# Graph attention with target chunks of 1280 in two passes of two heads, adjacency kept in SBUF

### Which function is being tuned?

```python
# x (8192, 128) f32, adj (8192, 8192) of 0.0 and 1.0, 4 heads of 32 features
h_prime = (x @ weight.T).reshape(n, heads, f_out)
alpha_src = jnp.sum(h_prime * att_src, axis=-1)
alpha_dst = jnp.sum(h_prime * att_dst, axis=-1)
C = alpha_src[None, :, :] + alpha_dst[:, None, :]
adj_t = adj_matrix.T[..., None]
tau = adj_t * jnp.exp(jnp.maximum(0.2 * C, C))
tau_sum = jnp.sum(tau, axis=1, keepdims=True)
att_weights = tau / tau_sum
z = jnp.einsum('mnh,nhf->mhf', adj_t * att_weights, h_prime)
gat = z.reshape(n, heads * f_out) + bias
out = layernorm(x + gat)        # over the last axis, eps 1e-5
```

### What does the change do?

Chunks become one of 768, five of 1280 and one of 1024 targets. Each chunk is done in two passes of two heads; the order of the halves alternates, so that the second pass of a chunk and the first of the next use the same two heads. The adjacency of a chunk stays in SBUF (all 64 tiles) for both passes. The value table holds two heads only; both halves are stored to DRAM once, and reloaded in eight pieces for every second pass from chunk 1 on. A matmul of adjacency has 132 columns and serves both heads; blocks 8 and 9 of a 1280 chunk lie in the spare columns of the first four banks, and need one adjacency matmul of 66 columns for each head. In 8 of 32 groups, from chunk 1 on, both heads use flat masks: four matmuls of 66 columns. The sums leave PSUM by pairs of blocks: ScalarE copies the low parts, VectorE adds the high parts to them from PSUM. The bias enters as one more matmul (one row of ones) for each projection tile.

```diff
     NG = NT // G
-    MB = 6
+    HP = 2
+    MB = 10
     MC = MB * P
-    BLOCKS = [MB] * (NT // MB)
-    if NT % MB:
-        BLOCKS.append(NT % MB)
+    FIRST = 6
+    BLOCKS = [FIRST] + [MB] * ((NT - FIRST) // MB)
+    BLOCKS.append(NT - sum(BLOCKS))
...
-    LAST = NCH - 1
+    NPS = NCH * (H // HP)
+    LAST = NPS - 1
+    BANKS = 8
+    assert H == 2 * HP and BLOCKS[-1] == BANKS
...
+    RX = 4
+    EARLY = 4
+    FIRST_PARTS = [(0, 2), (2, 4), (4, 8)] + [(t, t + 8) for t in range(8, NT, 8)]
+    PARTS = sorted([(a // G, 0, a, b) for a, b in FIRST_PARTS] +
+                   [(a // G + 10, 1, a, a + 8) for a in range(0, NT, 8)])
...
+    vals_dram = nc.dram_tensor("vals_dram", (2, P, NT * HP * VT), FP16, kind="Internal").ap()
+    def chunk(k):
+        return k // 2
+    def half_of(k):
+        return (k % 2) ^ (chunk(k) % 2)
+    def start_of(c):
+        return sum(BLOCKS[:c])
+    def blocks_of(k):
+        return BLOCKS[chunk(k)]
+    def width(k):
+        return P * blocks_of(k)
...
     def head_place(j, h):
-        if h < SIDE:
+        if j < BANKS:
             return j, h * VA
-        return MB + j // SIDE, j % SIDE * VA
...
-    def split(c, g):
-        return 0 < c < LAST and g % 2 == 1
+        return HP * (j - BANKS) + h, HP * VA
+    def pairs(k):
+        nb = blocks_of(k)
+        out = []
+        for a in range(0, min(nb, BANKS), 2):
+            extra = BANKS + a // 2
+            out.append((slice(a, a + 2), extra if extra < nb else None))
+        return out
+    def pairs_before(k):
+        return sum(len(pairs(i)) for i in range(k))
+    SIDES = [slice(0, BANKS // 2), slice(BANKS // 2, BANKS)]
+    RZ = 2
+    def split(k, g):
+        return k >= 2 and g % 4 == 1
     def splits_before(i):
-        return sum(split(k // NG, k % NG) for k in range(i))
-    def dve_share(c, g):
-        if c == 0:
-            return 8 if g < EARLY else 3
-        if c == LAST:
-            return 4 if g % 3 else 3
-        return 4 if g in (0, 2, 4, 7, 13, 17, 22, 24, 28, 30) else 3
+        return sum(split(n // NG, n % NG) for n in range(i))
+    def dve_share(k, g):
+        if k == 0:
+            return 4 if g < EARLY else 1
+        if g % 2 or g == 4:
+            return 2 if k % 2 and g == 21 else 1
+        return 1 if k % 2 == 0 and g in (8, 14, 16) else 2
...
+        masks_raw = sb("masks_raw", [P, RING * HP * G * MC // 4], F32)
+        masks = masks_raw[:].bitcast(FP8).rearrange("p (r h t m) -> p r h t m", r=RING, h=HP, t=G)
+        masks16 = masks_raw[:].bitcast(U16).rearrange("p (r h t m) -> p r h t m", r=RING, h=HP, t=G)
+        flat_raw = sb("flat", [P, RZ * HP * G * MC // 4], F32)
+        flat = flat_raw[:].bitcast(FP8).rearrange("p (r h t m) -> p r h t m", r=RZ, h=HP, t=G)
+        flat16 = flat_raw[:].bitcast(U16).rearrange("p (r h t m) -> p r h t m", r=RZ, h=HP, t=G)
...
+        adj_raw = sb("adj8", [P, NT, MC // 4], F32)
+        adj8 = adj_raw[:].rearrange("p t m -> p (t m)").bitcast(FP8).rearrange("p (t m) -> p t m", t=NT)
+        adj16 = adj_raw[:].rearrange("p t m -> p (t m)").bitcast(U16).rearrange("p (t m) -> p t m", t=NT)
...
+        feat = adj_raw[:, :, FIRST * P // 4:FIRST * P // 4 + F]
+        drow_raw = sb("drow", [P, 2, HP * MC], F32)
+        stage_raw = sb("stage", [P, MB * HP * 2 * W], F32)
+        stage = stage_raw[:].rearrange("p (j h s w) -> p j h s w", h=HP, s=2, w=W)
+        x_res = sb("x_res", [P, MB, F], F32)
...
+            def load_scores(k):
+                hs = slice(half_of(k) * HP, half_of(k) * HP + HP)
+                b = start_of(chunk(k))
+                src = scratch[hs, b * P:b * P + width(k)].rearrange("(a h) m -> a h m", a=1)
+                sp.dma_start(scores_row(k), src.to_broadcast([P, HP, width(k)])).then_inc(drow_loaded[k % 2], 16)
...
+            sp.wait_ge(flat_w_ready, 1)
             load_scores(1)
             load_x(0)
-            load_x(1)
-            for c in range(NCH):
-                if c + 2 < NCH:
-                    sp.wait_ge(act_masks, NG * (c + 1))
-                    sp.wait_ge(dve_masks, NG * (c + 1))
-                    load_scores(c + 2)
...
-                if c < LAST:
+            for r, (_, s, a, b) in enumerate(PARTS):
+                sp.wait_ge(vals_ready, r + 1)
+                sp.dma_start(vals_dram[s][:, value_columns(a, b)], vals16[:, value_columns(a, b)]).then_inc(
+                    vals_stored, 16)
+                sp.wait_ge(vals_stored, 16 * (r + 1))
+            for k in range(NPS):
+                if k >= 2 and k % 2 == 0:
+                    for q in range(NG // RX):
+                        cols = value_columns(q * RX * G, (q + 1) * RX * G)
+                        sp.wait_ge(slot_free, NG * k + RX * (q + 1))
+                        sp.dma_start(vals16[:, cols], vals_dram[half_of(k + 1)][:, cols]).then_inc(
+                            vals_loaded[q], 16)
+                    c = chunk(k) - 1
                     sp.wait_ge(out_ready, c + 1)
-                    sp.dma_start(out_b[:, target_blocks(c)], x_res[:, c % 2, 0:BLOCKS[c]]).then_inc(out_stored, 16)
-                    if c + 2 < NCH:
-                        sp.wait_ge(out_stored, 16 * (c + 1))
-                        load_x(c + 2)
-            for s, js in enumerate(sides(LAST)):
+                    sp.dma_start(out_b[:, target_blocks(c)], x_res[:, 0:BLOCKS[c]]).then_inc(out_stored, 16)
+                    sp.wait_ge(out_stored, 16 * (c + 1))
+                    load_x(c + 1)
...
+            def load_adj(c, u):
+                b = start_of(c)
+                pool.dma_start(adj8[:, u * UNIT * G:(u + 1) * UNIT * G, 0:P * BLOCKS[c]],
+                               adj_u[u][:, :, b * P:(b + BLOCKS[c]) * P]).then_inc(adj_loaded[u], 16)
...
+                load_adj(0, u)
+            pool.wait_ge(products_ready, 2 * NP)
+            for c in range(1, NCH):
+                for u in range(UPC):
+                    pool.wait_ge(slot_free, NG * (2 * c - 1) + 3 * u + UNIT)
+                    load_adj(c, u)
+                inverse_std(c - 1, slice(0, BLOCKS[c - 1]))
...
-                i = NG * c + g
+            def compare(k, g):
+                i = NG * k + g
                 if g == 0:
-                    act.wait_ge(drow_loaded[c % 2], 16 * (c // 2 + 1))
+                    act.wait_ge(drow_loaded[k % 2], 16 * (k // 2 + 1))
                 if i >= RING:
                     act.wait_ge(slot_free, i - RING + 1)
-                d = scores_row(c)
-                for h, t in compares(c, g)[1]:
+                d = scores_row(k)
+                for h, t in compares(k, g)[1]:
                     n = g * G + t
-                    last = nc.scalar.activation(masks[:, i % RING, h, t, 0:P * BLOCKS[c]], d[:, h], ACT.Sigmoid,
-                                                scale=STEEP, bias=s_steep[:, n, h:h + 1], saturate=False)
+                    hh = half_of(k) * HP + h
+                    last = nc.scalar.activation(masks[:, i % RING, h, t, 0:width(k)], d[:, h], ACT.Sigmoid,
+                                                scale=STEEP, bias=s_steep[:, n, hh:hh + 1], saturate=False)
                 last.then_inc(act_masks, 1)
...
+            def copy_lows(k, n):
+                js, extra = pairs(k)[n]
+                act.wait_ge(*sums_complete(k, n))
+                last = nc.scalar.activation(stage[:, js].rearrange("p j h s w -> p j (h s) w"),
+                                            halves(js)[:, :, :, 1], ACT.Copy, scale=1.0 / LO)
+                if extra is not None:
+                    last = nc.scalar.activation(stage[:, extra], extra_halves(js)[:, :, :, 1], ACT.Copy,
+                                                scale=1.0 / LO)
+                last.then_inc(lows_out, 1)
...
+            for i in range(EARLY, NG * NPS):
+                compare(i // NG, i % NG)
+                for r in range(3, NP - 1):
+                    if PARTS[r][0] == i:
+                        high_parts(r + 1)
+                if i >= NG and i % NG == 3:
+                    k = i // NG - 1
+                    if k:
+                        act.wait_ge(y_ready, k)
+                    for n in range(len(pairs(k))):
+                        copy_lows(k, n)
...
+            def group_adj(i):
+                g = i % NG
+                m16 = width(i // NG) // 2
+                return adj16[:, g * G:(g + 1) * G, 0:m16].unsqueeze(1).to_broadcast([P, HP, G, m16])
             def and_adj(i):
-                u = i // UNIT
-                m16 = P * BLOCKS[i // NG] // 2
-                dve.wait_ge(adj_loaded[u % AU], 16 * (u // AU + 1))
+                g = i % NG
+                dve.wait_ge(adj_loaded[g // UNIT], 16 * (chunk(i // NG) + 1))
                 dve.wait_ge(act_masks, i + 1)
                 dve.wait_ge(dve_masks, i + 1)
-                m = masks16[:, i % RING, :, :, 0:m16]
-                a = adj16[:, u % AU, i % UNIT, :, 0:m16].unsqueeze(1).to_broadcast([P, H, G, m16])
```

(160 more changed lines are left out.)

377 lines of the change are left out of this document (149 added, 228 removed).

### What does the profiler show before the change?

The page is one execution under the profiler, slowest core; times in us unless marked ns, Lnnn a source line. Parts: engine busy times, 40 slices in busy tenths (PEclk is TensorE's granted clock), DMA queues, the critical chain, the costliest instruction groups (busy, mean ns, idle before and its releaser), DMA issues.

```text
span 1474.9 us, 54148 instructions
## 1 busy us (share of the span) xinstructions
PE 1419.1 (96%) x24716; PEld 1414.6 (96%) x24716; DVE 1418.8 (96%) x2035; ACT 1394.2 (95%) x1767; POOL 193.6 (13%) x209
## 2 busy tenths in 40 slices
PE   5699979999999999999999999999999999999996
PEld 5699979999999999999999999999999999999996
DVE  4999989998999999999999999999999999999897
ACT  3799999999999999999999999999999999999993
POOL 1000001210021121002102110210201021020120
PEclk9899999999999999999999999999999999999999
DMA  8554776587488649648874974876396477737642
GB/s 201 46 45 41 85 106 49 47 119 55 35 88 93 50 38 126 56 35 82 97 52 34 128 55 38 78 98 54 33 126 57 39 74 87 54 30 75 45 30 35
DMA packets 117513, 100.29 MB, mean 68 GB/s; under 512 B 3852, under 2 KB 111012, under 8 KB 117156
## 3 DMA queue, kind: packets, MB, share of 16 engines
q0 software_dynamic: 92928, 67.12, 57.9%
q1 hardware_dynamic: 24356, 29.70, 7.1%
HBM read 293.80 MB, written 4.34 MB: 202 GB/s over the span
## 4 chain that ended last, share of the span: by engine, by line
PE 80%; ACT 11%; DVE 6%; issue 2%; DMA 1%; SPq 0%; POOLq 0%; DVEq 0%; POOL 0%; ACTq 0%
PE psum L763 52%; PE psum L767 20%; ACT masks_raw L372 9%; PE psum L770 7%; DVE masks_raw L451 3%; DVE fin L520 1%; ACT vals_am L360 1%; DMA drow<-first_dst_scores_dram 1%; ACT vals_a L360 0%; PE psum L733 0%; DVE masks_raw L559 0%; DMA vals_am<-in_xT_dram 0%; ACT vals_am L350 0%; DVE fin L592 0%; DVE fin L585 0%
## 5 line engine op out<-in xcount | busy, mean ns | idle before, releaser
L763 PE MATMUL psum<-vals_am,masks_raw 128*128 128x132 f16 (+1 forms) x16384 | 1396.2, 217 | 33.3 <-DVE masks_raw L559 26.9
L372 ACT ACTIVATE masks_raw<-drow,s_steep 128x768 fp8e4<-128x768 f32 (+1 forms) x1639 | 1329.9, 907 | 8.9 <-PE psum L770 8.8
L763 PEld LDWEIGHTS psum<-vals_am,masks_raw 128*128 128x128 fp8e4 x16384 | 1007.4, 97 | 36.3 <-DVE masks_raw L559 18.2
L767 PE MATMUL psum<-vals_a,adj 128*128 128x198 f16 x4096 | 1011.3, 247 | 0.0
L451 DVE TENSOR_SCALAR masks_raw<-drow,s_neg 128x768 fp8e4<-128x768 f32 (+1 forms) x1177 | 644.9, 603 | 20.9 <-PE psum L770 17.9
L559 DVE TENSOR_TENSOR masks_raw<-masks_raw,adj 128x3072 uint16<-128x3072 uint16 (+1 forms) x352 | 597.6, 1698 | 8.2 <-issue 8.2
L770 PE MATMUL psum<-vals_a,adj 128*128 128x66 f16 x2368 | 459.7, 194 | 0.0
L767 PEld LDWEIGHTS psum<-vals_a,adj 128*128 128x128 fp8e4 x4096 | 402.5, 98 | 0.0
L770 PE MATMUL psum<-vals_a,flat 128*128 128x66 f16 x1728 | 334.9, 194 | 0.0
L321 POOL DMA_DIRECT2D adj<-in_adj_dram x176 | 144.3, 822 | 1036.3 <-PE psum L770 1017.7
L770 PEld LDWEIGHTS psum<-vals_a,adj 128*128 128x128 fp8e4 x2368 | 227.0, 96 | 0.0
(11 more groups left out here) (59 smaller groups left out, 154.3 us busy)
## 6 DMA issues: line engine op xcount, KB each, us to landing
adj<-in_adj_dram POOLq DMA_DIRECT2D x160, 384.0 KB, 7.6
drow<-dst_scores_dram SPq DMA_DIRECT2D x9, 1536.0 KB, 9.7
vals_am<-in_xT_dram SPq DMA_DIRECT2D x8, 512.0 KB, 5.2
adj<-in_adj_dram POOLq DMA_DIRECT2D x16, 256.0 KB, 6.1
fin<-in_x_dram SPq DMA_DIRECT2D x10, 384.0 KB, 7.2
out_dram<-fin SPq DMA_DIRECT2D x10, 384.0 KB, 4.9
drow<-first_dst_scores_dram SPq DMA_DIRECT2D x1, 1536.0 KB, 7.8
drow<-dst_scores_dram SPq DMA_DIRECT2D x1, 1024.0 KB, 9.7
```

Source lines behind the costliest of these rows:

```text
L372: last = nc.scalar.activation(masks[:, i % RING, h, t, 0:P * BLOCKS[c]], d[:, h], ACT.Sigmoid, scale=STEEP, bias=s_steep[:, n, h:h + 1], s ...
L763: nc.tensor.matmul(psum[:, bank, o:o + w], masks[:, i % RING, h, t, js], vals_am[:, n, h, 0:w], start=n == 0 and o == 0, stop=False, skip_ ...
L767: nc.tensor.matmul(o, a8, vals_a[:, n, 0:SIDE], start=False, stop=n == NT - 1, skip_group_check=True)
```

### What were the times without the change?

| | |
|---|---|
| time, median of 3 runs | 1478.88 us (1478.06 to 1479.16) |
| profiled execution | 1476.78 us, span 1474.9 us, granted clock 0.989 |
| TensorE busy | 1419.1 us (96%), 24716 instructions |
| VectorE busy | 1418.8 us (96%), 2035 instructions |
| ScalarE busy | 1394.2 us (95%), 1767 instructions |
| VectorE comparisons (L451) | 1177, 644.9 us |
| VectorE ANDs (L559), nearly all 3072 uint16 elements | 352, 597.6 us, mean 1698 ns |
| first mask matmul | at 43.3 us |
| projection matmuls in the setup (L733) | 128 records for 64 matmuls, 18.2 us |
| TensorE idle before L763 | 33.3 us in all, 26.9 of it for VectorE's AND (L559), nearly none between 300 and 1400 us |
| DMA queue q0 (adjacency, cast to fp8) | 67.12 MB, 57.9% of the 16 engines' span |

### Faster or slower?

New time over old: 1.0103, so slower.

The changed kernel takes 1494.75 us (median, 1490.21 to 1498.51) beside 1479.02 us (1478.06 to 1481.39) for the kernel before on the same chip: ratio 1.0103, 95% interval [1.0072, 1.0134]. It is 1% slower, and the interval leaves out 1; 1449 us was forecast. The profiled execution has a span of 1492.2 us and a granted clock of 0.973.

The account below looks back on a forecast made before the run. It took TensorE, VectorE and ScalarE all as full, with ScalarE as tight as TensorE after the change. First chunk to 205 us, five chunks 1055, last 174, tail 11: span 1445, time 1449 us, range 1428 to 1495.

Parts of the forecast that it names:

- the bias matmuls delay the start by some 6 us: Setup: the added bias matmuls were to make the main loop start only some 6 us later.
- about as now: First chunk of 768 targets: its two passes, paced by ScalarE, were to end near 205 us, about as before.
- 1055 + 174 + 11: After the first chunk: five 1280 chunks at 211 us make 1055, the last chunk, bound by ScalarE, 174, the tail 11.
- A wide chunk was put at 211 us: 1280 chunks: TensorE needs 209 us and ScalarE 208, VectorE about 201; 1% is added for waits.
- the forecast's price: TensorE's matmuls: columns/2.4 ns plus 3.5 ns each, giving 1345 us in all after the change, 44 us less.
- The way to be slower that I named: 66-column matmuls held by weight loads at 53 ns, not 31, add 163 us, ending near 1610; slower overall had chance 0.20.
- the forecast span of 1445 us: Whole kernel: first chunk ending near 205 us, wide chunks 1055, last chunk 174, tail 11; time 1449 us.

### Why was the prediction wrong?

- **Direction and size.** Forecast: 1449 us, faster with a chance of 0.76. Measured: 1494.75 us, slower by 1.03% [0.72, 1.34]. The main cause is the setup: the bias, added by 64 fp32 matmuls of one row there, moved the first mask matmul (the start of the main loop) from 43.3 to 70.5 us. With these matmuls taken out the kernel took 1465.78 us, 0.9% faster than before [0.75, 1.05]; the same matmuls, on zeros, put into the kernel before made it 26 us slower (1505.41 against 1479.48). With the bias row in fp16 the kernel took 1473.32 us and the first mask matmul came at 43.05 us.
- **The step that failed: "the bias matmuls delay the start by some 6 us".** The price of one matmul could be read: 128 records took 18.2 us before. Doubling them adds 16 to 18 us of TensorE work, and I took most of it to be hidden behind the xT loads and the copies out of PSUM. But TensorE ran without a gap through five of eight batches even before (9.56 us for 80 records), so little could hide. On top of it the granted clock fell: 0.73 from 20 to 30 us and 0.56 from 30 to 60 us, where TensorE was busy for 10.00 of 10 and 28.48 of 30 us; the kernel before had 1.00 from 20 to 30 us. The account of the 27.2 us: 64 bias matmuls at 0.256 us are 16.4 us; at the slower pace they took 8.2 us more (24.6 in all), and the projections, which had taken 18.2 us, took 9.3 us more (27.5; with the bias row in fp16 they took 18.4). That makes 33.9 us, of which about 7 fell into time in which TensorE had been idle. More than half of the delay is thus the slower pace, a term that the forecast didn't have.
- **Second step that failed: the first chunk "about as now".** I took its two passes to end near 205 us, some 156 us behind a start at 49, with ScalarE as their pace. They took 178.9 us, where the kernel before takes 160.5. The step priced the two passes as one, as if ScalarE's work could move between them. It can't: the tables for all four heads are built in the first pass, beside masks for two heads, so that this pass takes 106.6 us where TensorE needs 67 (384 x 0.176), and the second pass has nothing left to catch up with (72.3 us, TensorE busy for 68.9). With the second table left out the first pass took 90.0 us and the kernel 1476.77 us, 18 us less. Of these 16.6 us in the pass, 8.7 are ScalarE's own work on the table, and 6.5 its wait until a part of the first table was stored. Moving 14 of the chunk's comparisons from ScalarE to VectorE changed nothing (1494.12 us): VectorE was then busy for 9.93 to 9.97 of every 10 us between 100 and 170 us.
- **What was right: the wide chunks.** The sum had 1055 + 174 + 11 = 1240 us behind the first chunk; the trace shows 1242.8, against 1271.1 before. A wide chunk was put at 211 us and took 212.1 on average ((1309.8 - 249.4)/5). Without flat masks, everything else kept, the kernel took 70.5 us more, where the forecast's price (columns/2.4 ns plus 3.5 ns for each matmul) gives 70. So this part was right in its mechanism, and not only in its sum.
- **The way to be slower that I named didn't happen.** It was that matmuls of 66 columns in a row are held at 53 ns by their weight loads, 163 us in all. They take 30 ns each (four in 0.12 us). The kernel became slower in a place to which the forecast gave one clause. The Trainium skill, page "TensorE: Matmul & The Clock Gate", section "Back-to-back issue gap", puts a stream of weight load and matmul at about 81 ns for 128 columns; here six matmuls with 792 columns together, 132 on average, take 0.35 us, 58 ns each, and the measurement decides.
- **The account.** Against the forecast span of 1445 us, the setup is 21 us off (70.5 against 49), the first chunk 23 us (178.9 against 156), the rest 3 us: 47 us in all, which is 1492.2 less 1445. The two costs weren't taken out together in one run; if the gains add, 29 and 18 us, the kernel would take about 1448 us, an estimate. What stays open is why the granted clock falls while TensorE is full of fp32 matmuls, half of them of one row, and stays at 1.00 from 20 to 30 us when these are in fp16. Open too is what a better share would give in the first pass with one table: it took 90.0 us where TensorE needs 67, with ScalarE busy for 85.5 us of it and VectorE for 71.5.

### What carries over to other kernels?

A kernel whose steady stretch is balanced to a per cent is decided at its ends: price what a change adds to the setup and to the first tile with the same care as the inner loop, and ask there which engine has no gap. Splitting the heads into two passes halved what TensorE does in one pass, but not what is done once; put one-time work (tables, copies) where a pass has slack, look at what it has to wait for, and sum each pass by itself. A bias by matmul is cheap in fp16 (0.07 us a tile here) and dear in fp32 (0.26 to 0.49 us), and here the fp32 form also slowed the matmuls beside it.

### What did the runs show of the hardware?

- From 30 to 60 us the granted clock was 0.56 while TensorE was nearly always busy on fp32 matmuls, half of them of one row: in the changed kernel for 28.48 of 30 us, in the kernel before with 64 such matmuls put in for 30.00 of 30. With the one-row matmuls in fp16 it stayed at 1.00 from 20 to 30 us, with TensorE busy for 10.00 of 10 us. The Trainium skill, page "TensorE: Matmul & The Clock Gate", section "What's actually happening", has it that idleness throttles TensorE and activity releases it; the rows here show a fall without idleness. Neither the fp32 form nor the one row lowered it by itself in these runs: the kernel before had 1.00 from 14 to 24 us, with 80 records of fp32 projections of 128 rows and 9.63 of 10 us busy, and the fp16 matmuls had one row too. But those in fp16 filled only about a fifth of TensorE's time (0.57 of 2.62 us), so the two aren't cleanly parted.
- An fp32 matmul of one row costs what one of 128 rows costs (2.05 us for eight, each with 136 columns, in both cases).
- Sixteen adjacency loads of 384 KB issued at once for the first chunk took 30.2 us to land (median), where the later loads of 640 KB, issued one by one, took 10.6 us. The first three value stores, of 198, 198 and 396 KB, were issued at 69.44, 86.28 and 91.96 us, each when the one before it had landed, and ScalarE's wait of 6.5 us was for the third; the stores of 792 KB took 3.3 us (median). The DMA share was above 1.1 from 30 to 90 us; that this slowed the first stores was not tried.
